# First stage of a decoder-layer kernel: the orders of all five engines written anew, Wo's guess totalled last

## The chip, the cores and the metric

One Trainium2 chip, one program on 8 cores. The time is device microseconds of the slowest core, the median of 3 executions. Each core takes 256 queries of one of four sequences; nothing is exchanged between the cores.

## The reference, cut to what matters

A decoder layer of three parts on x (4 x 512 x 1024): self-attention with quantised projections, cross-attention to a context of 64, and eight low-rank experts. The change touches only what comes before the scores of the self-attention:

```python
x = x + _L0_attn_ref(_layernorm(x), ln_w, ln_b, Wq, Wk, Wv, Wo)
...
normed = _layernorm(hidden_states, ln_w, ln_b)
q, k, v = (_bitlinear(normed, W) for W in (Wq, Wk, Wv))
q, k = _rope(q), _rope(k)
...
def _bitlinear(x, w): return einsum('...i,oi->...o', _act_quant(x), _weight_quant(w))
def _act_quant(x):
    scale = 127 / clip(max(abs(x), axis=-1), 1e-05)
    return clip(round(x * scale), -128, 127) / scale
def _weight_quant(w):
    scale = 1.0 / clip(mean(abs(w)), 1e-05)
    return clip(round(w * scale), -1.0, 1.0) / scale
```

A weight can be made into -1, 0, 1 only once the mean of |w| over the whole matrix is known, so Wq's last piece must have landed before any of it is multiplied.

## The kernel before, in words

The kernel has blocks one after the other, each with its five engines' instructions written out by hand, and a barrier between them. The first, `project`, is the one that the diff changes; `attend_and_finish` follows it. SP issues the loads (L280 to L290): x in four tiles of 128 tokens, Wk in rows (for its exact sum), Wv, Wk, then Wq in eight pieces of 512 KB, then Wo in eight. Waits are semaphores, and an engine takes its instructions strictly in the written order, so an instruction that waits holds all behind it on its engine.

- VectorE (DVE) takes the moments of token tiles 0 and 1 (`stats`, L82 and L89), multiplies by the weights of the norm (`weigh_centred`, L551), waits for ScalarE's moments of tiles 2 and 3 (L623), takes the root of all four tiles' variances (`ln_factors`, L555 to L560: one first guess and three steps of three small instructions), adds the bias (L563) and takes each token's largest (L572). It then clips the integers of Wv and Wk (`clip_integers`, L143), the 1024-column units of Wq (L143; two units also scaled here, L591), turns keys (`turn_keys`, L602 to L604), takes the low halves of values (L615), totals the guess of Wo into a step (`spacing`, L126 to L129), turns the four halves of the queries (L602 to L604), adds two of them (L679) and takes two low halves (L686).
- ScalarE (ACT) sums |W| (L417, L429, L435), lays the transposed tokens from PSUM into SBUF (`lay_act`, L385), scales four units of Wq (L389), takes high halves of values (L396), keys (L404) and queries (L414), and sums a row block of Wo, the guess (L479).
- GpSimd (POOL) scales Wv and Wk (`divide`, L492), makes the tokens integers (L488), scales two units of Wq (L495), adds the halves of keys and queries (L500, L511) and takes low halves (L505, L516).
- TensorE (PE) totals the partial sums over partitions (L301, L312), transposes the tokens (`transpose_act`, L323), multiplies keys and values (`project_kv`, L344: 8 products of 512 columns a tile) and queries (L367: 4 products for each of 8 units), and between these has products that nothing reads, to keep its clock up (`keep_warm`, L108).

On PE the order decides: the total of Wq stands ahead of the keys and values of tiles 0 and 1, those ahead of the transposes of tiles 2 and 3. On ACT `lay_act` of tiles 2 and 3 stands between the first and the second scaled unit of Wq. On DVE the step of Wo's guess stands ahead of all turns of the queries:

```python
            dve.wait_ge(totalled, GUESS_O + 1)
            dve.wait_ge(pos_o_in, 16)
            spacing(dve, ch, step_o[:], pos_o[:], guess[:], psW[:, GUESS_O:GUESS_O + 1], D * P)
            for i in range(HALF_TURNS):
                buf, at = turn_half(i)
```

Of the kernel before, what the change touches and what calls it, by code (L numbers as in the profile page):

```python
# [14 lines left out]
I32 = mybir.dt.int32  # L15
# [98 lines left out]
WARM_TOTAL, WARM_QUERIES, WARM_OUT = 5, 8, 10  # L114
# [43 lines left out]
def project(nc, a, keep):  # L158

    ctx = ExitStack()  # L160
    with ctx:
# [35 lines left out]
        moments = sb("moments", [P, QT, 3], F32)  # L197
# [24 lines left out]
        moment, act_stats = sem("moment"), sem("act_stats")  # L222
        tok_scale, q_magic = sem("tok_scale"), sem("q_magic")
# [69 lines left out]
        def _(pe):  # L293
# [10 lines left out]
            def total_q():  # L304
                pe.wait_ge(scaled[WK], 1)
                num = SUMS_ACT + 2
                for i in range(num):
                    if i < SUMS_ACT + 1:
                        pe.wait_ge(summed_q, i + 1)
                    else:  # L310
                        pe.wait_ge(summed_last, 1)
                    mm = pe.matmul(psW[:, TOTAL_Q:TOTAL_Q + 1], ones[:], wpart[:, i:i + 1], start=(i == 0), stop=(i == num - 1))  # L312
                    if i == SUMS_ACT - 1:
                        keep_warm(pe, WARM_TOTAL, psX[:, 0:2 * P], ones[:].bitcast(F16)[:, 0:P], ones[:].bitcast(F16))
                mm.then_inc(totalled, 1)

# [30 lines left out]
            total_q()  # L347
# [11 lines left out]
            for u in range(UNITS_Q):  # L359
                n, kp = divmod(u, KP)  # L360
                pe.wait_ge(limited[WQ], u + 1)
                if u == KP:
                    pe.wait_ge(kv_free, 1)
                    pe.wait_ge(cos_k, 1)
                for k in (2 * kp, 2 * kp + 1):
                    for t in range(QT):
                        mm = pe.matmul(psQ[2 * n + t], aT[:, k, t * P:(t + 1) * P],  # L367
                                       Wt[:, k, 2 * KV + n * S:2 * KV + (n + 1) * S], start=(k == 0), stop=(k == KC - 1))
                        if k == KC - 1:
                            mm.then_inc(q_full, 1)  # L370
# [10 lines left out]
        def _(act):  # L381
# [55 lines left out]
            def moments_of(t):  # L437
                act.wait_ge(x_in[t], 16)
                own = moments[:, t - QT]
                act.activation(junk[:, t % 2, :], xt[:, t, :], ACT.Copy, scale=-1.0 / D, accum_out=own[:, 0:1]).then_inc(moment, 1)  # L440
                act.wait_ge(moment, t - QT + 1)
                act.activation(junk[:, t % 2, :], xt[:, t, :], ACT.Square, bias=own[:, 0:1], accum_out=own[:, 1:2]).then_inc(act_stats, 1)
# [5 lines left out]
            moments_of(3)  # L448
# [4 lines left out]
            act.wait_ge(act_stats, QT)  # L453
# [7 lines left out]
            for i in range(3):  # L461
                sum_wq(i)
            lay_act(0)
            sum_wq(3)
            lay_act(1)
            sum_last_half()
            act.wait_ge(scaled[WQ], 1)
            for u in range(UNITS_Q):
                if u in SCALED_ON_ACT:
                    scale_unit(u)  # L470
                if u in (1, 2):
                    lay_act(QT + u - 1)
                if u == 3:
                    values_high(0)
            for t in range(1, NT):
                values_high(t)
# [8 lines left out]
        def _(pool):  # L485
# [31 lines left out]

            pool.wait_ge(raw_v_in, 16)
# [3 lines left out]
            for t in range(NT):  # L522
                to_integers(t)
            pool.wait_ge(scaled[WQ], 1)
            for u in SCALED_ON_POOL:
                scale_unit(u)
            for t in range(NT):
                turn_keys(t)
            keys_low()
            for i in range(QT):  # L530
                turn_queries(i)
            for i in range(HALF_TURNS):
# [4 lines left out]
        def _(dve):  # L537
# [1405 lines left out]
```

## Time and profile before

| | |
|---|---|
| median of 3 runs (lowest to highest) | 263.39 us (262.19 to 273.03) |
| the profiled execution | 263.3 us |
| span of its slowest core, core 6 | 261.5 us (8 cores: 256.3 to 261.5) |
| PE, DVE, ACT, POOL busy on it | 82%, 76%, 58%, 49% |
| the first instruction of DVE in the block that follows | starts 72.94 us into the span |

The trace is of core 6 unless another is named. Times start with the span; the first stage is the stretch to 72.94 us, and the rest of the span, 188.6 us, is `attend_and_finish`. Line numbers are those of the kernel before. A row of the timeline has the start, the time from the first start to the last end, the engine, the line, the operation, what it writes and reads, the count, and in brackets the idle time ahead of it with what ended it.

### The profile page before, as it was taken

How to read it: one execution, taken by the hardware profiler on the slowest of the kernel's cores; microseconds unless marked ns; L12 is line 12 of the kernel's file. 1: busy time of each engine (PE TensorE's matmuls, PEld its weight loads, DVE VectorE, ACT ScalarE, POOL GpSimd, SP SyncE). 2: the span in 40 equal slices, each digit the busy share in tenths (PEclk: the TensorE clock that was granted, in tenths of full speed). 3: DMA queues.
4: the chain of work that ended last, by engine and by line, in shares of the span. 5: the costliest groups of instructions: out<-in, count | busy, mean ns of one | idle time of the engine just before them, and what ended most of it. 6: DMA issues, size and time to landing. Idle time of an engine off the chain costs nothing.

```text
span 261.5 us, 5491 instructions; the slowest of 8 cores (256.3 to 261.5 us)
## 1 busy us (share of the span) xinstructions
PE 213.7 (82%) x2167; PEld 138.0 (53%) x2167; DVE 199.7 (76%) x397; ACT 151.3 (58%) x247; POOL 127.8 (49%) x154
## 2 busy tenths in 40 slices
PE   3701279999767868688999989699989999999984
PEld 1201264544333335465776656555889977564651
DVE  0749985486989999799996999667896744776774
ACT  1186681761526899995997796936327645433220
POOL 0002735125422499899377488342298966301140
PEclk9999999999999999999999999869999999999999
DMA  5999999100049932034442209875000000000004
GB/s 109 305 345 320 329 322 340 52 1 0 0 86 274 350 98 83 6 95 127 118 151 83 84 12 253 298 209 199 4 0 3 3 3 0 3 0 0 3 0 162
DMA packets 11612, 31.55 MB, mean 121 GB/s; under 512 B 4162, under 2 KB 4546, under 8 KB 10948
## 3 DMA queue, kind: packets, MB, share of 16 engines
q1 hardware_dynamic: 11008, 31.07, 38.2%
q8 instruction: 17, 0.28, 0.4%
q10 hardware_dynamic: 580, 0.14, 0.3%
q14 instruction: 7, 0.06, 0.1%
HBM read 30.14 MB, written 1.05 MB: 119 GB/s over the span
## 4 chain that ended last, share of the span: by engine, by line
PE 39%; DVE 19%; ACT 10%; issue 3%; DVEq 0%; ACTq 0%
PE a_psO L1119 9%; DVE a_nm L1600 5%; PE a_psM L1119 5%; DVE a_lo L1604 4%; ACT a_pt L1360 4%; PE a_psM L1145 3%; PE a_psM L1028 2%; ACT a_junk L1371 2%; PE a_psS L1056 2%; PE a_psC L1119 2%; PE a_psS L108 2%; PE a_psC L1088 2%; PE a_psS L1130 2%; DVE Wo L133 2%; ACT wq_hi L1365 1%
## 5 line engine op out<-in xcount | busy, mean ns | idle before, releaser
L1536 POOL TENSOR_TENSOR a_lo<-a_pt 128x512 f16<-128x512 f32 x40 | 48.4, 1228 | 26.4 <-ACT a_pt L1360 26.3
L1360 ACT ACTIVATE a_pt<-a_psS 128x512 f32<-128x512 f32 x64 | 36.6, 586 | 10.9 <-PE a_psS L1056 10.6
L1600 DVE TENSOR_REDUCE a_nm<-a_psM 128x1 f16<-128x512 f32 x60 | 39.6, 686 | 4.1 <-PE a_psM L1028 3.7
L1056 PE MATMUL a_psS<-a_st 97*128 97x512 f16 x64 | 24.4, 381 | 4.4 <-ACT a_pt L1360 4.4
L1073 PE MATMUL a_psO<-heads,a_lo 128*128 128x33 f16 x256 | 25.4, 178 | 1.9 <-issue 1.9
L1071 PE MATMUL a_psO<-heads,a_pt 128*128 128x33 f16 x256 | 25.5, 178 | 0.3 <-DVE xt L1612 0.3
L1072 PE MATMUL a_psO<-heads,a_pt 128*128 128x32 f16 x256 | 25.3, 177 | 0.0
L1028 PE MATMUL a_psM<-a_st 96*128 96x512 f16 x60 | 22.3, 379 | 3.1 <-DVE a_nm L1600 2.7
L1071 PEld LDWEIGHTS a_psO<-heads,a_pt 128*128 128x128 bf16 x256 | 21.8, 97 | 5.2 <-issue 0.7
L1072 PEld LDWEIGHTS a_psO<-heads,a_pt 128*128 128x128 bf16 x256 | 20.8, 97 | 4.0
L1073 PEld LDWEIGHTS a_psO<-heads,a_lo 128*128 128x128 f16 x256 | 20.6, 96 | 2.0 <-issue 2.0
L1604 DVE TENSOR_TENSOR a_lo<-a_pt 128x512 f16<-128x512 f32 x24 | 19.0, 817 | 0.0
L1404 ACT ACTIVATE a_st<-a_psS 128x512 f16<-128x512 f32 (+1 forms) x16 | 7.8, 489 | 15.2 <-PE a_psS L1190 11.1
L1344 ACT ACTIVATE a_st<-a_psT 96x1024 f16<-96x1024 f16 (+1 forms) x16 | 12.7, 792 | 5.1 <-PE a_psT L1019 5.1
L492 POOL TENSOR_SCALAR p_Wt<-p_raw_v,wr 128x2048 int16<-128x2048 f32 x1 | 2.0, 1972 | 24.2 <-DVE wr L585 24.2
L108 PE MATMUL a_psO<-heads,id 128*128 128x380 f16 x46 | 12.7, 325 | 1.3 <-DVE xt L1612 1.3
L1558 POOL TENSOR_TENSOR va<-va,seed 128x1 f32<-128x1 f32 x4 | 0.8, 188 | 26.1 <-DVE seed L1650 26.1
L1664 DVE TENSOR_TENSOR a_st<-a_psS,a_st 128x512 f16<-128x512 f32 (+1 forms) x16 | 8.8, 552 | 4.4 <-ACT a_st L1404 4.4
L323 PE MATMUL p_psT<-id,p_y 128*128 128x128 f32 x32 | 6.0, 350 | 7.2 <-POOL p_y L488 5.0
L1119 PE MATMUL a_psO<-a_zT_hi,wq_late_hi 128*128 128x128 f16 x64 | 10.9, 220 | 0.8 <-DVE a_lo L1679 0.8
L1119 PE MATMUL a_psO<-a_zT_hi,wq_late_lo 128*128 128x128 f16 x64 | 10.9, 219 | 0.0
L1119 PE MATMUL a_psO<-a_zT_lo,wq_late_hi 128*128 128x128 f16 x64 | 10.9, 219 | 0.0
(300 smaller groups left out, 671.5 us busy)
## 6 DMA issues: line engine op xcount, KB each, us to landing
p_raw_q<-wqT SPq DMA_DIRECT2D x8, 512.0 KB, 21.8
a_raw<-woT SPq DMA_DIRECT2D x8, 512.0 KB, 3.7
xt<-x SPq DMA_DIRECT2D x4, 512.0 KB, 8.9
Wo<-wo_nat SPq DMA_DIRECT2D x4, 512.0 KB, 21.3
a_raw<-wq SPq DMA_DIRECT2D x4, 512.0 KB, 7.2
a_pt<-wout SPq DMA_DIRECT2D x4, 512.0 KB, 8.2
a_raw<-wout SPq DMA_DIRECT2D x3, 512.0 KB, 12.4
p_nat_k<-wk_nat SPq DMA_DIRECT2D x1, 1024.0 KB, 13.0
```

The source lines that it names most:

```text
L108: pe.matmul(bank, lhs, rhs, start=True, stop=True)
L1028: pe.matmul(bank[:], st[0:96, g % ST_RING, 1 + pr, t * P:(t + 1) * P], st[0:96, g % ST_RING, 0, :], start=True, stop=True).then_inc(m_full, 1)
L1056: pe.matmul(psS[step % 2][:], st[0:97, g % ST_RING, 0, c * P:(c + 1) * P], st[0:97, g % ST_RING, 1 + pr, :], start=True, stop=True).then_i ...
L1071: pe.matmul(bank[:, t, :], pt_hi[h % 3][:, c, q], Vs[:, c, g, 0:DH + 1], start=(c == 0), stop=False)
L1072: pe.matmul(bank[:, t, 0:DH], pt_hi[h % 3][:, c, q], Vs[:, c, g, DH + 1:], start=False, stop=False)
L1073: mm = pe.matmul(bank[:, t, :], lo[:, h % 3, c, q], Vs[:, c, g, 0:DH + 1], start=False, stop=(c == NT - 1))
L1119: mm = pe.matmul(bank, l, r, start=(first and i == 0), stop=(last and i == len(terms) - 1))
L1344: act.activation(st[0:96, g % ST_RING, first:first + num, :].rearrange("p a q -> p (a q)"), psT[0:96, 0:num * S], ACT.Copy).then_inc(t_fre ...
L1360: act.activation(pt[:, h % 3, c, :], psS[step % 2][:], ACT.Exp).then_inc(s_free, 1)
L1536: ins = pool.tensor_tensor(lo[:, h % 3, c, :], pt[:, h % 3, c, :], pt_hi[h % 3][:, c, :], ALU.subtract)
L1600: dve.tensor_reduce(nm[:, g % 2, t, pr:pr + 1], bank_of(w)[0][:], AX.X, ALU.max, negate=True).then_inc(m_free, 1)
L1604: ins = dve.tensor_tensor(lo[:, h % 3, c, :], pt[:, h % 3, c, :], pt_hi[h % 3][:, c, :], ALU.subtract)
```

## The change

It rewrites `project` alone; SP's loads and `attend_and_finish` stay as they are. DVE takes the moments of tile 3 in place of ACT. The root of the variances is taken in two pairs of tiles, the first guess on DVE, the three steps of four small instructions each on POOL. On POOL the tokens of tiles 0 and 1 become integers ahead of Wv and Wk. On PE the transposes of tiles 0 and 1 go between the totals, the keys and values of tiles 0 and 1 and the transposes of tile 2 go ahead of the total of Wq, and the unread products are placed anew (5, 12 and 18 of 256 columns; the 8 ahead of the queries go). On ACT the lays of tile 2 go ahead of the scaled units, those of tile 3 behind the first one. The units of Wq are scaled on other engines (POOL 1 and 4, ACT 0, 3, 7, 5, DVE 2 and 6), both of DVE's in a row, and clipped and multiplied in a new order. Wo's guess is made into a step behind the queries' turns.

```diff
-WARM_TOTAL, WARM_QUERIES, WARM_OUT = 5, 8, 10
+WARM_FIRST, WARM_KEYS, WARM_REST, WARM_OUT = 5, 12, 18, 10
...
-        SCALED_ON_POOL = (1, 5)
-        SCALED_ON_DVE = (2, 6)
-        SCALED_ON_ACT = tuple(u for u in range(UNITS_Q) if u not in SCALED_ON_POOL + SCALED_ON_DVE)
-        KEYS_AT = (1, 3)
+        SCALED_ON_ACT, SCALED_ON_POOL, SCALED_ON_DVE = (0, 3, 7, 5), (1, 4), (2, 6)
+        LIMITED = (2, 1, 0, 6, 3, 7, 4, 5)
+        MULTIPLIED = (2, 1, 0, 3), (6, 7, 4, 5)
...
             total(TOTAL_V, [wsum[:, 0:1]])
+            fill(WARM_FIRST)
+            transpose_act(0)
             pe.wait_ge(summed_k, 1)
             total(TOTAL_K, [wsum[:, 1:2]])
-            for t in range(QT):
-                transpose_act(t)
+            transpose_act(1)
+            fill(WARM_KEYS)
...
-            total_q()
             pe.wait_ge(lnw_read, 1)
             pe.wait_ge(limited[WK], 1)
             pe.wait_ge(limited[WV], 1)
             project_kv(0)
             project_kv(1)
-            for t in range(QT, NT):
-                transpose_act(t)
+            transpose_act(2)
+            fill(WARM_REST)
+            total_q()
+            transpose_act(3)
             pe.wait_ge(ln_read, 1)
-            for t in range(QT, NT):
-                project_kv(t)
-            keep_warm(pe, WARM_QUERIES, psX[:], Wt[:, 0, 0:P], Wt[:, 0, 0:S])
...
+            project_kv(2)
+            project_kv(3)
+            project_q(0)
+            pe.wait_ge(cos_k, 1)
+            project_q(1)
             pe.wait_ge(guessed_o, 1)
             total(GUESS_O, [wsum_o[:, 0:1]])
-            pe.wait_ge(kv_free, NT)
+            pe.wait_ge(cos_k, NT)
...
             moments_of(2)
-            moments_of(3)
...
+            def refine_factors(i):
+
+                own = slice(2 * i, 2 * i + 2)
+                r_, t_, v_ = rs[:, own], tmp[:, own], va[:, own]
+                pool.wait_ge(seeded, i + 1)
+                for n in range(3):
+                    links.link(pool.tensor_tensor(t_, r_, r_, ALU.mult))
+                    links.link(pool.tensor_tensor(t_, t_, v_, ALU.mult))
+                    links.link(pool.tensor_scalar(t_, t_, -0.5, 1.5, ALU.mult, ALU.add))
+                    ins = pool.tensor_tensor(r_, r_, t_, ALU.mult)
+                    if n < 2:
+                        links.link(ins)
+                ins.then_inc(factors, 1)
...
+            for u in SCALED_ON_DVE:
+                scale_unit(u)
+            for u in LIMITED[0:3]:
+                clip_unit(u)
+            values_low(2)
+            clip_unit(LIMITED[3])
+            turn_keys(2)
...
+            turn_queries(0)
+            turn_queries(1)
+            turn_queries(2)
+            add_turned(2)
+            turn_queries(3)
+            add_turned(3)
...
+            queries_low(1)
             dve.wait_ge(totalled, GUESS_O + 1)
             dve.wait_ge(pos_o_in, 16)
             spacing(dve, ch, step_o[:], pos_o[:], guess[:], psW[:, GUESS_O:GUESS_O + 1], D * P)
...
+            queries_low(3)
```

TensorE, around the total of Wq. p_psW takes the totals, p_psA keys and values (L344, now L348), p_psT0 and p_psT1 the transposes, p_psX the unread products. Before:

```order
L323 MATMUL p_psT1<-id32,p_y 128x128 x3
L312 MATMUL p_psW<-p_wpart,ones 128x1 [waits p_summed_q,p_scaled1]
L312 MATMUL p_psW<-p_wpart,ones 128x1 [waits p_summed_q] x3
L108 MATMUL p_psX<-ones 128x256 x5
L312 MATMUL p_psW<-p_wpart,ones 128x1 [waits p_summed_q]
L312 MATMUL p_psW<-p_wpart,ones 128x1 [waits p_summed_last]
L344 MATMUL p_psA<-p_Wt,p_aT 128x512 [waits p_limited2,p_t_free,p_limited1,p_lnw_read]
```

TensorE, the same stretch now:

```order
L108 MATMUL p_psX<-ones 128x256 x12
L348 MATMUL p_psA<-p_Wt,p_aT 128x512 [waits p_limited2,p_t_free,p_limited1,p_lnw_read]
L348 MATMUL p_psA<-p_Wt,p_aT 128x512 x7
L348 MATMUL p_psA<-p_Wt,p_aT 128x512 [waits p_t_free]
L348 MATMUL p_psA<-p_Wt,p_aT 128x512 x7
L325 MATMUL p_psT0<-id32,p_y 128x128 [waits p_t_free,p_q_magic]
L325 MATMUL p_psT0<-id32,p_y 128x128 x3
L325 MATMUL p_psT1<-id32,p_y 128x128 [waits p_t_free]
L325 MATMUL p_psT1<-id32,p_y 128x128 x3
L108 MATMUL p_psX<-ones 128x256 x18
L312 MATMUL p_psW<-p_wpart,ones 128x1 [waits p_summed_q,p_scaled1]
```

The sixteen products of keys and values, eight transposes and eighteen unread products have moved ahead of Wq's total.

ScalarE, from the sum of Wq's last half piece (p_wpart) to the last unit of Wq that it scales (p_Wt from p_raw_q); p_aT takes the lays. Before:

```order
L435 ACTIVATE p_junk,p_wpart<-p_raw_q 128x512 [waits p_summed_q,p_raw_q_in7]
L389 ACTIVATE p_Wt<-p_raw_q,wr 128x2x512 [waits p_scaled0]
L385 ACTIVATE p_aT<-p_psT0 128x4x128 [waits p_t_full]
L385 ACTIVATE p_aT<-p_psT1 128x4x128 [waits p_t_full]
L385 ACTIVATE p_aT<-p_psT0 128x4x128 [waits p_t_full]
L385 ACTIVATE p_aT<-p_psT1 128x4x128 [waits p_t_full]
L389 ACTIVATE p_Wt<-p_raw_q,wr 128x2x512
```

ScalarE, the same stretch now:

```order
L437 ACTIVATE p_junk,p_wpart<-p_raw_q 128x512 [waits p_summed_q,p_raw_q_in7]
L398 ACTIVATE heads<-p_psA,p_sx 128x8x32 [waits p_kv_full]
L393 ACTIVATE p_aT<-p_psT0 128x4x128 [waits p_t_full]
L393 ACTIVATE p_aT<-p_psT1 128x4x128 [waits p_t_full]
L446 ACTIVATE p_Wt<-p_raw_q,wr 128x2x512 [waits p_scaled0]
L393 ACTIVATE p_aT<-p_psT0 128x4x128 [waits p_t_full]
L393 ACTIVATE p_aT<-p_psT1 128x4x128 [waits p_t_full]
L398 ACTIVATE heads<-p_psA,p_sx 128x8x32 [waits p_kv_full]
L446 ACTIVATE p_Wt<-p_raw_q,wr 128x2x512
```

The lays of tile 2 have moved ahead of the first scaled unit; one pair of lays is left between the first and the second.

VectorE, the end of the block: turns of the queries (p_turn_c, p_turn_s) and the step of Wo's guess (p_guess). Before:

```order
L126 TENSOR_SCALAR p_guess<-p_psW 128x1 [waits p_pos_o_in,p_totalled]
L127 TENSOR_SCALAR step_o<-pos_o_rows,p_guess 128x8 [waits p_dve_links]
L128 TENSOR_SCALAR step_o<-step_o 128x8 [waits p_dve_links]
L129 TENSOR_SCALAR step_o<-step_o 128x8 [waits p_dve_links]
L602 SCALAR_TENSOR_TENSOR p_turn_c<-p_psT0,p_sx_q,p_cs 128x512 [waits p_q_full]
```

VectorE, the same end now:

```order
L651 TENSOR_TENSOR p_turn_c<-p_turn_c,p_turn_s 128x512 [waits p_cos_done]
L729 TENSOR_TENSOR heads<-p_turn_c,heads 128x16x32 [waits p_hi_done]
L126 TENSOR_SCALAR p_guess<-p_psW 128x1 [waits p_pos_o_in,p_totalled]
L127 TENSOR_SCALAR step_o<-pos_o_rows,p_guess 128x8 [waits p_dve_links]
L128 TENSOR_SCALAR step_o<-step_o 128x8 [waits p_dve_links]
L129 TENSOR_SCALAR step_o<-step_o 128x8 [waits p_dve_links]
L729 TENSOR_TENSOR heads<-p_turn_c,heads 128x16x32 [waits p_hi_done]
```

The wait for Wo's total has moved from ahead of the queries' turns to between the last two low halves.

## Rows read from the trace of the kernel before

**Rows 1.** Spans and granted clock of the cores: the slowest.

```profile
core 6: 261.5 us, clock 0.987
```

**Rows 2.** Timeline of DVE, 40 to 73 us: start, us, engine, line, work.

```profile
40.88 0.16 DVE L584 TENSOR_SCALAR wm<-p_psW 128x1 f32<-128x1 f32 x1 [2.20 <-PE p_psW L312]
...
42.53 1.61 DVE L143 TENSOR_SCALAR p_Wt<-p_Wt 128x1024 f16<-128x1024 int16 x2 [1.02 <-ACT p_Wt L389]
44.32 0.48 DVE L602 SCALAR_TENSOR_TENSOR p_turn_c<-p_psA,p_sx_k,p_cs 128x256 f32<-128x256 f32 x1 [0.18 <-PE p_psA L344]
...
45.24 0.74 DVE L591 TENSOR_SCALAR p_Wt<-p_raw_q,wr 128x1024 int16<-128x1024 f32 x1
46.02 0.83 DVE L143 TENSOR_SCALAR p_Wt<-p_Wt 128x1024 f16<-128x1024 int16 x1
50.47 0.43 DVE L143 TENSOR_SCALAR p_Wt<-p_Wt 128x1024 f16<-128x1024 int16 x1 [3.62 <-ACT p_Wt L389]
...
56.43 1.26 DVE L615 SCALAR_TENSOR_TENSOR heads<-p_psA,p_sx,heads 128x256 f16<-128x256 f32 x3
60.96 0.16 DVE L126 TENSOR_SCALAR p_guess<-p_psW 128x1 f32<-128x1 f32 x1 [3.27 <-PE p_psW L301]
...
66.26 1.55 DVE L679 TENSOR_TENSOR p_turn_c<-p_turn_c,p_turn_s 128x512 f32<-128x512 f32 x1
...
71.81 0.69 DVE L686 TENSOR_TENSOR heads<-p_turn_c,heads 128x512 f16<-128x512 f32 x1 [0.28 <-ACT heads L414]
72.94 0.48 DVE L1595 MEMSET a_st<- 1x512 f16 x1 [0.44 <-PEq L161]
```

**Rows 3.** Busy time by stretch: us, then PE, PEld, DVE, ACT, POOL, clock, DMA.

```profile
40.88:72.50 31.62, 29.39 (x134) 13.58 (x132) 22.90 (x51) 15.06 (x19) 12.81 (x11) 1.00 0.18 63
```

**Rows 4.** Timeline of PE, 38 to 73 us.

```profile
38.98 1.23 PE L108 MATMUL p_psX<-ones 128*128 128x256 f16 x5
...
40.71 5.73 PE L344 MATMUL p_psA<-p_Wt,p_aT 128*128 128x512 f16 x16
46.27 1.04 PE L323 MATMUL p_psT<-id,p_y 128*128 128x128 f32 x8
...
48.55 3.62 PE L344 MATMUL p_psA<-p_Wt,p_aT 128*128 128x512 f16 x16
...
60.78 3.61 PE L108 MATMUL p_psA<-p_Wt 128*128 128x512 f16 x16
...
69.31 2.76 PE L108 MATMUL p_psT<-p_Wt 128*128 128x512 f16 x12 [1.47 <-DVE p_turn_s L604]
```

**Rows 5.** Timeline of PE on core 2: its first keys and values.

```profile
40.11 4.81 PE L344 MATMUL p_psA<-p_Wt,p_aT 128*128 128x512 f16 x16
```

**Rows 6.** Timeline of ACT, 38 to 47 us.

```profile
38.67 0.19 ACT L435 ACTIVATION_READ_ACCUMULATOR p_junk<-p_raw_q 128x1 f32 x1
...
46.91 1.09 ACT L385 ACTIVATE p_aT<-p_psT 128x512 f16<-128x512 f32 x2 [4.48 <-PE p_psT L323]
```

**Rows 7.** Timeline of POOL: two places of the first stage, one near the end.

```profile
41.34 2.52 POOL L495 TENSOR_SCALAR p_Wt<-p_raw_q,wr 128x1024 int16<-128x1024 f32 x2 [1.38 <-DVE wr L585]
...
59.34 2.13 POOL L505 TENSOR_TENSOR heads<-p_turn_c,heads 128x1024 f16<-128x1024 f32 x1 [2.02 <-ACT heads L404]
...
250.04 0.19 POOL L1564 TENSOR_SCALAR part<-part 128x1 f32<-128x1 f32 x1
250.31 0.19 POOL L1565 TENSOR_TENSOR rest<-rest,part 128x1 f32<-128x1 f32 x1
```

**Rows 8.** Timeline of DVE, 9 to 34 us.

```profile
9.74 1.29 DVE L82 BATCH_NORM_STATS2 p_bn<-xt 128x6 f32<-128x512 f32 x2 [1.20 <-DMA xt<-x]
...
16.81 0.17 DVE L623 TENSOR_SCALAR p_mv<-p_moments 128x2 f32<-128x2 f32 x1 [3.04 <-ACT p_junk L442]
...
19.27 2.47 DVE L551 SCALAR_TENSOR_TENSOR p_y<-xt,p_mv,p_psA 128x1024 f32<-128x1024 f32 x2
...
32.27 1.26 DVE L563 SCALAR_TENSOR_TENSOR p_y<-p_y,p_rs,p_psA 128x1024 f32<-128x1024 f32 x1
```

More of the change, by code:

```diff
@@ L196, in project @@
         held = sb("held", [P, 1], F32)
-        moments = sb("moments", [P, QT, 3], F32)
+        moments = sb("moments", [P, 3], F32)
         rs = sb("rs", [P, NT], F32)
@@ L345, in project_kv, with project_q @@
                 mm.then_inc(kv_full, 1)
-            total_q()
+            def project_q(n):
+                units = MULTIPLIED[n]
+                for u in units:
+                    pe.wait_ge(limited[WQ], LIMITED.index(u) + 1)
+                    kp = u % KP
+                    for k in (2 * kp, 2 * kp + 1):
+                        for t in range(QT):
+                            mm = pe.matmul(psQ[2 * n + t], aT[:, k, t * P:(t + 1) * P], Wt[:, k, 2 * KV + n * S:2 * KV + (n + 1) * S],
+                                           start=(k == 2 * (units[0] % KP)), stop=(k == 2 * (units[-1] % KP) + 1))
+                            if u == units[-1] and k % 2 == 1:
+                                mm.then_inc(q_full, 1)
             pe.wait_ge(lnw_read, 1)
@@ L438, in moments_of, with scale_unit @@
                 act.wait_ge(x_in[t], 16)
[L439 to L442, printed above, removed]
+                act.activation(junk[:, 0, :], xt[:, t, :], ACT.Copy, scale=-1.0 / D, accum_out=moments[:, 0:1]).then_inc(moment, 1)
+                act.wait_ge(moment, 1)
+                act.activation(junk[:, 1, :], xt[:, t, :], ACT.Square, bias=moments[:, 0:1], accum_out=moments[:, 1:2]).then_inc(act_stats, 1)
+            def scale_unit(u):
+                act.activation(as_integers(unit_out(u)), unit_in(u), ACT.Copy, scale=wr[:, WQ:WQ + 1]).then_inc(rounded_act, 1)
             act.dma_start(lnr[:, 0, :], a["ln_w"].unsqueeze(0)).then_inc(ln_in, 16)
@@ L460, in _ @@
             add_pair(nat_k[:], wsum[:, 1:2]).then_inc(summed_k, 1)
-            for i in range(3):
-                sum_wq(i)
             lay_act(0)
+            sum_wq(0)
+            lay_act(1)
+            sum_wq(1)
+            sum_wq(2)
+            values_high(0)
             sum_wq(3)
-            lay_act(1)
             sum_last_half()
+            values_high(1)
+            lay_act(2)
             act.wait_ge(scaled[WQ], 1)
[L468 to L476, printed above, removed]
+            scale_unit(0)
+            lay_act(3)
+            values_high(2)
+            scale_unit(3)
+            values_high(3)
+            scale_unit(7)
+            scale_unit(5)
             act.wait_ge(nat_o_in[0], 16)
@@ L521, in _ @@
             divide(WK, raw_k[:], Wt[:, :, 0:KV])
-            for t in range(NT):
-                to_integers(t)
+            to_integers(2)
+            to_integers(3)
             pool.wait_ge(scaled[WQ], 1)
-            for u in SCALED_ON_POOL:
-                scale_unit(u)
-            for t in range(NT):
+            scale_unit(1)
+            turn_keys(0)
+            scale_unit(4)
+            for t in range(1, NT):
                 turn_keys(t)
-            keys_low()
             for i in range(QT):
                 turn_queries(i)
+            keys_low()
             for i in range(HALF_TURNS):
```

141 lines of the change are left out of this document (67 added, 74 removed).

## The prediction

> **What bounds the kernel now.** I looked first at the spans of the cores: core 6 is the slowest, with 261.5 us [rows 1]; the profiled execution took 263.3, so 1.8 us lie around the span, and the median of the runs, 263.39, is 0.1 above it. All sums below are made against 263.3 on core 6. The change ends where the second block begins, at 72.94 us [rows 2]. The rest of the span is 188.6 us of untouched instructions behind a barrier, so what counts is when the last engine reaches that barrier; I take it that the rest then follows as it does now.
>
> Second, the timeline of DVE, because its last low half runs from 71.81 to 72.50 and ends the stage; PE's last unread product ends at 72.07 [rows 2, 4]. Read it from the root of Wq's mean, at 40.88. From there to 72.50 are 31.62 us, of which DVE is busy 22.90 [rows 3]. The idle 8.72 us lie at named places [rows 2]: 1.02 for ACT's first scaled unit, 0.18 for PE's keys, 3.62 for ACT's second scaled unit, 3.27 for the total of Wo's guess, 0.28 for ACT's last high half; 0.35 are scraps.
>
> Third, ACT and PE, for who makes those waits. ACT is late with the second unit because it stands behind the lays of tiles 2 and 3, and ACT idles 4.48 us for their transposes [rows 6], which PE has behind the sixteen products of keys and values, 40.71 to 46.27 [rows 4]. The wait of 3.27 is a matter of order alone: PE totals Wo's guess behind all queries' products, and DVE stands at it although the first queries' products come ahead of the others.
>
> Last, PE's clock. The sixteen products at 48.55 take 3.62 us, 0.216 from start to start when the last one's latency of about 0.16 is left out; the sixteen at 40.71 take 5.73, that is 5.57 in starts. With 0.427 for a slow product (twice as long) and 0.216 for a fast one, ten were slow: PE ran them at its lower level, 1.2 GHz, and rose to 2.4 at about 45.0 [rows 4]. The clock column reads 1.00 all through [rows 3], so the starts are what tells it.
>
> **The change part by part.** *To the clip of Wk's integers.* Before, DVE is past it at 32.27 [rows 8]. The wait for ACT's moments goes (3.04), and so does the wait of 1.20 for tile 1, beside which tile 0's weighing now stands. From 16.81 to 19.27 DVE takes 2.46 us for thirteen small instructions, two that copy moments and eleven of the root; six stay, two of them in a second pair, for about 0.9: minus 1.6. Tile 3's moments come in: 1.29 and a combining step, 1.6. Two additions of the bias move ahead, 2 x 1.26 = 2.5. A wait for tile 3 to land I put at 0.5, from 0 to 1.5. Sum: 32.27 - 3.04 - 1.20 - 1.6 + 1.6 + 2.5 + 0.5 = 31.0. The three root steps on POOL are twelve instructions, 0.27 from start to start [rows 7], 3.3 a pair; the first pair is wanted by DVE about four microseconds after its first guess (a weighing and tile 3's moments lie between), the second much later, so their cost is nothing; without that cover it is 3.3.
>
> *To the root of Wq.* PE begins the sixteen products at 31.2. They are free to start 9.5 us sooner, but PE has not been at work long: I take the 5.6 of before again. Bounds: 3.5 with the clock already up (16 x 0.216), 6.8 with none of them fast (16 x 0.427). Then eight transposes at 0.109 (1.04 with the last one's latency [rows 4]), 0.9; eighteen unread products, half of the 0.213 that five take now (1.23 in all), 1.9, from 1.9 to 3.8; the six partial totals at 0.213, 1.3, which now run one behind the other. 31.2 + 5.6 + 0.9 + 1.9 + 1.3 + 0.2 = 41.1 for the root, against 40.88. So the total, which cannot come before ACT's last partial sum at 38.86 [rows 6], is no sooner than it was: what PE gains ahead it spends on products and fills that now stand in front. Ends: 39.2 with the clock up at the keys, 44 to 45 with it down through fills and totals.
>
> *From the root to the end, DVE.* Of the 22.90 busy microseconds, one turn of keys (44.32 to 45.24, 0.92), two low values (0.42 each [rows 2]) and two small constants (0.24) now stand before the root: 20.9 are left, with 0.35 of scraps 21.25. The waits of 3.62 and 3.27 go: the lays of tile 2 are ahead of the root, and the guess of Wo is summed by ACT and totalled by PE while DVE turns queries. The wait of 1.02 is filled by a turn of keys and DVE's own two units.
>
> What comes instead is the meeting with POOL. At 50.47 a clip takes 0.43 alone [rows 2]. Beside POOL's scaled units two take 1.61, and one beside a key addition 0.83 [rows 2, 7]. The new order sets DVE's two scaled units and first clips, some 2.9 us of work, beside two units and two key additions of POOL's, and an addition of queries beside the low keys (2.13 on POOL). I add 1.2, three clashes of 0.4; bounds 0 and 5.
>
> 41.1 + 21.25 + 1.2 = 63.6, against 72.50: 8.9 us sooner.
>
> The Trainium skill, SBUF — State Buffer, "Who interferes with whom", says that DVE and GpSimd share one pair of ports as an exclusive lock, and that the later one waits until the other's whole instruction is over. The trace agrees at 46.02, where the clip ends a clip's length behind POOL's addition. By that rule the clashes would cost their upper bound rather than 1.2.
>
> *The same stretch on PE.* Behind the last total, at 41.0, PE has eight transposes (0.9), sixteen products of keys and values (3.5), 32 of queries (6.9), Wo's total (0.3) and 16 + 16 + 12 unread products (9.5): 21.1 us, and about 0.6 of waits for lays. End at 62.7, or 2.8 behind DVE's last turn [rows 4], which stands some 3.7 before DVE's end (an addition, two low halves, the step of Wo): 62.7 again. So PE comes 0.9 before DVE. A faster DVE alone would win little more: the unread products, hidden today, are next in line.
>
> The forecast is 263.3 - 8.9 = 254.4 us.
>
> **The rivals.** *Ports.* If each POOL instruction in DVE's stretch holds it up in full, 2 x 1.26 + 2 x 0.73 + 2.13 = 6.1 in place of 1.2 (0.73 is the lone addition of keys, estimated from 2.13 for four times the columns with a fixed part): 4.9 later, 259.3. For it: the 1.61 and 1.55 [rows 2]. Against: today's 22.90 holds such clashes already, and POOL's instructions are often the ones that give way.
>
> *The total held by fills.* If the clock stays low through keys, fills and totals: 6.8 + 1.7 + 3.8 + 1.3 in place of 9.7, 3.9 later: 258.3. For it: PE ran low to 45.0 today though it was seldom idle from 38.98. Against: today the rise comes 4.3 us after the first product of keys, and on core 2 sixteen products took 4.81 [rows 5], five slow. The reverse, a clock up before the keys, gives the root at 39.2 and PE's end at 60.8: 1.9 sooner, 252.5; with no clash 251.3.
>
> *Given back later.* The second block's loads could start sooner and still wait for the same thing. Against: its instructions stand behind the barrier, and DMA is 18% busy from the root on [rows 3], so nothing of the first stage's loads is left to meet. If half were given back: 258.9.
>
> *Slower: the clock low to the end of the stage.* PE's queue from the keys on is 108 products of 512 columns, 16 transposes and 18 fills. At the low level each of the 108 costs 0.21 more; sixteen are counted as mostly slow already. Then: root at 45.0, and behind it 1.7 + 6.8 + 13.7 + 0.5 + 18.8 = 41.5, end at 86.6 against 72.5: 14.1 later, 277.4. It decides from the point where about 42 products more than ten are slow (8.9 / 0.21), that is, if the clock is still low some 24 us into the keys. Nothing in the trace shows that: at 48.55 and at 60.78 all run at 0.216 [rows 4].
>
> **How the numbers follow.** Forecast 0.67; ports 0.11; total held by fills 0.10; early clock 0.05; given back 0.04; slower 0.03. About 2%, 5.3 us, is what a measurement of this kernel can tell from no change: faster is under 258.1. The forecast and the early clock count as faster (0.72), as do a third of the ports and half of the fills with smaller sizes (0.03 and 0.05) and a part of what is given back (0.02): 0.82. The rest of these is the same, 0.15; slower 0.03. The range reaches from 251.2, early clock and no clash, to 258.6, where the held total and most of the ports' case lie in.
>
> **What would show it.** Right, if in the profile after the second block's first DVE instruction starts at about 64 in place of 72.94, DVE shows no wait over 1.5 us behind the root of Wq, the root comes within a microsecond of 40.88, and PE runs without a gap from the last total to its last unread product. The steps are wrong if the root comes after 43 (the fills), if clips and scaled units behind it take over 1 us each (the ports), or if the rest of the span is longer than 188.6 by over a microsecond. The forecast falls if PE's products of the queries start at 0.427, or if DVE waits anew for a unit of Wq or for a product of the queries.

## The result, and the profile after

The changed kernel takes 253.48 us in the median of 4 runs; the kernel before, run beside it, takes 263.67. The ratio is 0.9629, with a 95% interval from 0.9586 to 0.9673: faster, by 10.2 us between the medians. (Of each four runs the longest, 266.89 and 273.03, is a slow one, the first with the cores of one die at a lower granted clock, and is not in the ratio.) The forecast was 254.4.

The profiled execution took 253.01 us. First the spans of its cores, which answer to [rows 1]:

```profile
core 1: 250.7 us, clock 0.986
...
core 6: 249.8 us, clock 0.986
```

The slowest core is now core 1, so the rows that follow are of core 1 where those of before are of core 6; what is compared is also given as a mean over the eight cores, read from their timelines. VectorE (DVE), the answer to [rows 2, 8]; columns as there:

```profile
15.93 2.60 DVE L585 SCALAR_TENSOR_TENSOR p_y<-p_y,p_rs,p_psA 128x1024 f32<-128x1024 f32 x2 [0.16 <-POOL p_rs L532]
...
30.33 1.30 DVE L143 TENSOR_SCALAR p_Wt<-p_Wt 128x2048 f16<-128x2048 int16 x2
...
40.14 0.16 DVE L608 TENSOR_SCALAR wm<-p_psW 128x1 f32<-128x1 f32 x1 [1.76 <-PE p_psW L312]
...
41.31 2.07 DVE L612 TENSOR_SCALAR p_Wt<-p_raw_q,wr 128x1024 int16<-128x1024 f32 x2
43.30 2.46 DVE L143 TENSOR_SCALAR p_Wt<-p_Wt 128x1024 f16<-128x1024 int16 x3
45.68 0.47 DVE L638 SCALAR_TENSOR_TENSOR heads<-p_psA,p_sx,heads 128x256 f16<-128x256 f32 x1
...
55.13 2.51 DVE L651 TENSOR_TENSOR p_turn_c<-p_turn_c,p_turn_s 128x512 f32<-128x512 f32 x1
57.57 0.74 DVE L628 SCALAR_TENSOR_TENSOR p_turn_c<-p_psA,p_sx_q,p_cs 128x512 f32<-128x512 f32 x1
...
61.04 0.14 DVE L126 TENSOR_SCALAR p_guess<-p_psW 128x1 f32<-128x1 f32 x1
...
61.77 0.68 DVE L729 TENSOR_TENSOR heads<-p_turn_c,heads 128x512 f16<-128x512 f32 x1
62.88 0.48 DVE L1644 MEMSET a_st<- 1x512 f16 x1 [0.43 <-PEq L161]
```

Read it from the bottom. The second block begins at 62.88 (72.94 before), 0.43 behind the last low half, as it did. Between the root of Wq's mean, at 40.14, and that row no bracket names an idle time: the waits of 3.62 and 3.27 are gone, and DVE is busy 22.07 of 22.31 us, as the stretch that answers to [rows 3] shows (us, then PE, PEld, DVE, ACT, POOL, clock, DMA):

```profile
40.14:62.45 22.31, 21.29 (x102) 9.61 (x100) 22.07 (x44) 13.36 (x15) 13.92 (x11) 1.00 0.34 115
```

TensorE (PE), the answer to [rows 4]:

```profile
29.06 2.77 PE L108 MATMUL p_psX<-ones 128*128 128x256 f16 x12
31.73 4.30 PE L348 MATMUL p_psA<-p_Wt,p_aT 128*128 128x512 f16 x16
35.86 1.04 PE L325 MATMUL p_psT<-id,p_y 128*128 128x128 f32 x8
36.74 2.13 PE L108 MATMUL p_psX<-ones 128*128 128x256 f16 x18
38.70 1.40 PE L312 MATMUL p_psW<-p_wpart,ones 128*128 128x1 f32 x12
...
47.79 1.04 PE L359 MATMUL p_psT<-p_Wt,p_aT 128*128 128x512 f16 x4 [0.59 <-DVE p_Wt L143]
...
52.37 3.61 PE L108 MATMUL p_psA<-p_Wt 128*128 128x512 f16 x16
55.82 6.21 PE L108 MATMUL p_psT<-p_Wt 128*128 128x512 f16 x28
```

The first sixteen products of keys and values take 4.30 us (5.73 before): read by their starts as in the prediction, three of them ran at the lower level, 1.2 GHz, where ten did before. One wait is left behind the last total, 0.59 us for a unit that DVE clips, and the unread products end at 55.82 + 6.21 = 62.03, 0.42 ahead of DVE. ScalarE (ACT) and GpSimd (POOL), the answers to [rows 6, 7]:

```profile
37.30 0.19 ACT L437 ACTIVATION_READ_ACCUMULATOR p_junk<-p_raw_q 128x1 f32 x1
...
40.53 1.15 ACT L446 ACTIVATE p_Wt<-p_raw_q,wr 128x1024 int16<-128x1024 f32 x1 [1.70 <-DVE wr L609]
```

```profile
40.59 1.12 POOL L500 TENSOR_SCALAR p_Wt<-p_raw_q,wr 128x1024 int16<-128x1024 f32 x1 [3.96 <-DVE wr L609]
...
42.81 1.80 POOL L500 TENSOR_SCALAR p_Wt<-p_raw_q,wr 128x1024 int16<-128x1024 f32 x1
...
54.97 2.13 POOL L510 TENSOR_TENSOR heads<-p_turn_c,heads 128x1024 f16<-128x1024 f32 x1
```

ACT's last partial sum of Wq is ready at 37.49, yet the root comes at 40.14: the eighteen unread products and the six totals (twelve records) on PE stand between. The two POOL rows of one instruction, 1.12 and 1.80, show POOL held up too where it meets DVE.

Means over the eight cores, in us from the start of the span, where no range is given. "Rest" is the span less the start of the second block. The last column counts the cores on which the granted clock fell to 0.5 (1.2 GHz) between 145 and 175 us, well behind the change.

| kernel | first product of keys | root of Wq | root to second block, all cores | second block begins | rest | late fall, cores |
|---|---|---|---|---|---|---|
| before | 40.33 | 40.50 | 31.1 to 32.3 | 72.27 | 186.55 | 4 |
| changed | 30.80 | 39.12 | 22.7 to 22.8 | 61.87 | 187.45 | 7 |
| e1_b_guess_last | 40.40 | 40.58 | 28.6 to 30.3 | 69.84 | 186.20 | 4 |
| e2_b_keys_first | 37.17 | 44.76 | 24.4 | 69.16 | 186.59 | 2 |
| e3_a_guess_first | 30.82 | 39.03 | 25.2; 26.4 to 26.5 on four cores | 64.87 | 187.19 | 5 |
| e4_a_no_rest | 30.66 | 37.72 | 22.7; 23.2 on core 2 | 60.51 | 186.28 | 4 |
| e5_a_no_key_fills | 30.63 | 40.59 | 22.7 to 22.8 | 63.34 | 187.22 | 7 |
| e6_a_steps_six | 33.97 | 42.25 | 22.7 to 22.8 | 65.01 | 186.93 | 5 |
| e7_a_klow_late | 30.93 | 39.23 | 22.4 | 61.66 | 186.61 | 3 |
| e8_a_best | 30.84 | 38.02 | 22.4; 22.5 to 22.9 on three cores | 60.54 | 186.29 | 3 |
| e9_a_pool_small | 30.84 | 39.01 | 21.4 | 60.45 | 186.97 | 4 |

So the first stage gives 72.27 - 61.87 = 10.4 us back, and the rest takes 0.9 more. Behind the root every core of the changed kernel takes the same 22.75, and so it does in e5 and e6, however late the root: what comes ahead of the root is passed on whole.

### The profile page after: what moved, and what is told of

Read it like the earlier page. It is cut to its first block, busy times and chain, and to the rows that moved or that the text cites. A ratio compares the mean times of both kernels' runs of the same rounds, so it can differ in the third digit from the quotient of the medians.

```text
span 250.7 us, 5554 instructions; the slowest of 8 cores (246.7 to 250.7 us)
## 1 busy us (share of the span) xinstructions
PE 214.6 (86%) x2189; PEld 138.4 (55%) x2189; DVE 201.0 (80%) x394; ACT 148.7 (59%) x243; POOL 133.1 (53%) x178
## 4 chain that ended last, share of the span: by engine, by line
PE 41%; DVE 19%; ACT 11%; issue 3%; DVEq 0%; ACTq 0%
PE a_psO L1168 10%; DVE a_nm L1649 5%; PE a_psM L1168 5%; DVE a_lo L1653 4%; ACT a_pt L1409 4%; PE a_psM L1194 3%; PE a_psM L1077 3%; PE a_psS L1105 2%; ACT a_junk L1420 2%; PE a_psC L1168 2%; PE a_psC L1137 2%; DVE Wo L133 2%; PE a_psS L108 2%; ACT wq_hi L1414 1%; PE a_psS L1239 1%
## 5 line engine op out<-in xcount | busy, mean ns | idle before, releaser
L1077 PE MATMUL a_psM<-a_st 96*128 96x512 f16 x60 | 22.9, 393 | 2.8 <-DVE a_nm L1649 2.3
L1105 PEld LDWEIGHTS a_psS<-a_st 97*128 97x128 f16 x64 | 7.2, 113 | 7.1 <-ACT a_pt L1409 5.9
L1168 PE MATMUL a_psO<-a_zT_hi,wq_lo 128*128 128x128 f16 x64 | 10.9, 219 | 0.0
```

The source lines that it names most:

```text
L1077: pe.matmul(bank[:], st[0:96, g % ST_RING, 1 + pr, t * P:(t + 1) * P], st[0:96, g % ST_RING, 0, :], start=True, stop=True).then_inc(m_full, 1)
L1105: pe.matmul(psS[step % 2][:], st[0:97, g % ST_RING, 0, c * P:(c + 1) * P], st[0:97, g % ST_RING, 1 + pr, :], start=True, stop=True).then_i ...
L1168: mm = pe.matmul(bank, l, r, start=(first and i == 0), stop=(last and i == len(terms) - 1))
```

## The experiments

Ratios are to the kernel before, run beside it on the same chip, with 95% intervals. Kernels with b in the name start from the kernel before, those with a from the changed one.

**The guess of Wo alone.** The kernel before with the step of Wo's guess set ahead of the last low half:

```diff
-            dve.wait_ge(totalled, GUESS_O + 1)
-            dve.wait_ge(pos_o_in, 16)
-            spacing(dve, ch, step_o[:], pos_o[:], guess[:], psW[:, GUESS_O:GUESS_O + 1], D * P)
             for i in range(HALF_TURNS):
...
                 if low_on_dve(i):
+                    if i == HALF_TURNS - 1:
+                        dve.wait_ge(totalled, GUESS_O + 1)
+                        dve.wait_ge(pos_o_in, 16)
+                        spacing(dve, ch, step_o[:], pos_o[:], guess[:], psW[:, GUESS_O:GUESS_O + 1], D * P)
```

> The kernel before with one edit: the step of Wo's guess stands behind the queries' turns, ahead of the last low half. Theory (the unread products are next in line): DVE's wait of 3.27 goes, but PE's 44 unread products behind Wo's total then end last, about 70.4, so the second block begins at about 70.9 in place of 72.94 on the slowest core: 2.1 us gained, about 261.4. Rival (DVE alone sets the end): the whole 3.3 us, about 260.2.

Measured: 260.21 us, ratio 0.9916 (0.9884 to 0.9948); the second block begins 2.4 sooner. Core 1, PE's last unread products and DVE's last rows:

```profile
64.02 6.21 PE L108 MATMUL p_psT<-p_Wt 128*128 128x512 f16 x28
```

```profile
62.06 0.98 DVE L676 TENSOR_TENSOR p_turn_c<-p_turn_c,p_turn_s 128x512 f32<-128x512 f32 x1
...
68.05 0.68 DVE L687 TENSOR_TENSOR heads<-p_turn_c,heads 128x512 f16<-128x512 f32 x1
70.66 0.48 DVE L1596 MEMSET a_st<- 1x512 f16 x1 [1.92 <-PEq L161]
```

DVE is done at 68.73 and PE at 70.23: on every core the unread products took over the end, and the full 3.3 was not to be had. The theory held. That the time is the rival's 260.2 says nothing for the rival: the kernel before took 262.19 beside it, and the ratio stands for 2.2 us.

**The order of PE and ACT alone.** The kernel before with the keys and values of tiles 0 and 1 and the transposes of tile 2 ahead of Wq's total, and the lays of tile 2 ahead of the first scaled unit; the guess of Wo stays where it was.

```diff
-            total_q()
             pe.wait_ge(lnw_read, 1)
...
             project_kv(1)
-            for t in range(QT, NT):
-                transpose_act(t)
+            transpose_act(2)
+            total_q()
+            transpose_act(3)
...
             sum_last_half()
+            lay_act(2)
...
-                if u in (1, 2):
+                if u == 2:
                     lay_act(QT + u - 1)
```

> The kernel before with the new orders of PE and ACT around Wq's total alone: keys and values of tiles 0 and 1 and the transposes of tile 2 ahead of the total, the lays of tile 2 ahead of the first scaled unit, those of tile 3 behind it. Theory (the order pays only because DVE is done sooner with what stands ahead): the sixteen products start no sooner than 38, the root comes at 46 to 47 in place of 40.9, the wait of 3.62 for ACT's unit goes, and the block ends 1 to 3 us later, 264.5 to 266.5. Rival (the order of PE and ACT is the gain by itself): the wait of 3.62 goes and the root stays, about 260.

Measured: 259.78 us, ratio 0.9889 (0.9853 to 0.9925). My theory, slower by 1 to 3, fell. The root came 4.3 later in the mean, where it said 5 to 6, and from the root to the second block the mean shrank by more than that, from 31.8 to 24.4 us. DVE of core 3:

```profile
45.34 0.16 DVE L585 TENSOR_SCALAR wm<-p_psW 128x1 f32<-128x1 f32 x1 [6.76 <-PE p_psW L312]
...
46.99 1.66 DVE L143 TENSOR_SCALAR p_Wt<-p_Wt 128x1024 f16<-128x1024 int16 x2 [1.03 <-ACT p_Wt L389]
...
58.60 0.16 DVE L126 TENSOR_SCALAR p_guess<-p_psW 128x1 f32<-128x1 f32 x1 [0.38 <-PE p_psW L301]
```

The wait for ACT's second unit is gone, and the one for Wo's total is down from 3.27 to between 0.38 and 0.45 on every core, though the guess still stands ahead of all turns. So both waits of [rows 2] had a cause in common: keys, values and transposes stood on PE between the total and what DVE waited for. The second has another cure, as e1 shows: there the guess's new place alone takes it away, and leaves 3.35 for ACT's unit on core 1. What PE's order and ACT's order do singly was not tried.

**The guess put back.** The changed kernel with the step of Wo's guess ahead of the queries' turns again:

```diff
+            dve.wait_ge(totalled, GUESS_O + 1)
+            dve.wait_ge(pos_o_in, 16)
+            spacing(dve, ch, step_o[:], pos_o[:], guess[:], psW[:, GUESS_O:GUESS_O + 1], D * P)
             turn_queries(0)
...
             queries_low(1)
-            dve.wait_ge(totalled, GUESS_O + 1)
-            dve.wait_ge(pos_o_in, 16)
-            spacing(dve, ch, step_o[:], pos_o[:], guess[:], psW[:, GUESS_O:GUESS_O + 1], D * P)
```

> The changed kernel with the step of Wo's guess back ahead of the queries' turns. Theory: DVE comes to it at 50.7 and waits to 52.6 for PE's total, 1.8 us, and the end moves by as much: about 255.3. Rival (the wait costs what it cost before): 3.3 us, about 256.8. Second rival (hidden): no difference, 253.5.

Measured: 256.41 us, ratio 0.978 (0.9735 to 0.9825); the second block begins 3.0 later than in the changed kernel. One row of DVE on core 6, then PE's closing products on core 6 and on core 0:

```profile
52.75 0.16 DVE L126 TENSOR_SCALAR p_guess<-p_psW 128x1 f32<-128x1 f32 x1 [1.77 <-PE p_psW L301]
```

```profile
61.95 4.45 PE L108 MATMUL p_psT<-p_Wt 128*128 128x512 f16 x12 [2.32 <-DVE p_turn_s L630]
```

```profile
60.32 2.76 PE L108 MATMUL p_psT<-p_Wt 128*128 128x512 f16 x12 [2.31 <-DVE p_turn_s L630]
```

A wait of 1.77 comes back on DVE, as the theory had it, but the end moves by more than that, 2.5 on every core. In the changed kernel the step's four instructions (61.04 to 61.77 on core 1) fill time in which ACT writes its last high half; ahead of the turns their 0.7 us are added to the wait, and at the end DVE waits for that half instead (0.52 on core 0). PE stands idle 2.3 us for the late turns, and on four of the eight cores its granted clock then reads 0.5, the last twelve products take 4.45 in place of 2.76, and PE ends the stage: 26.4 from the root in place of 25.2. Placing the guess is worth 3.0 us in the new order, 2.5 of it on every core and the rest, in the mean, from PE's clock.

**No fills ahead of Wq's total.**

```diff
-            fill(WARM_REST)
```

> The changed kernel without the eighteen unread products ahead of Wq's total. Theory (the total is held by fills): the last partial sums are in at 37.5, the total follows at 37.9, the root at about 38.2 in place of 40.1, and the rest follows 1.5 to 2 us sooner, the clock staying up: 251.5 to 252. Rival (the fills keep the clock): the clock falls, products of keys and values of tiles 2 and 3 start 0.427 apart, 255 or more.

Measured: 250.46 us, ratio 0.9547 (0.9501 to 0.9593). PE of core 0:

```profile
31.19 3.61 PE L348 MATMUL p_psA<-p_Wt,p_aT 128*128 128x512 f16 x16 [0.40 <-DVE p_Wt L143]
35.04 1.09 PE L325 MATMUL p_psT<-id,p_y 128*128 128x128 f32 x8 [0.23 <-POOL p_y L492]
35.97 0.73 PE L312 MATMUL p_psW<-p_wpart,ones 128*128 128x1 f32 x6
...
37.83 0.61 PE L312 MATMUL p_psW<-p_wpart,ones 128*128 128x1 f32 x4 [0.43 <-ACT p_junk L436]
38.77 1.07 PE L325 MATMUL p_psT<-id,p_y 128*128 128x128 f32 x8 [0.34 <-ACT p_aT L392]
39.68 3.62 PE L348 MATMUL p_psA<-p_Wt,p_aT 128*128 128x512 f16 x16
```

The totals now wait for ACT's sums and not the other way about; the root and the second block both come 1.4 sooner, and the next sixteen products still take 3.62, so the gaps did not lower the clock here. The theory held, with 1.4 for its 1.5 to 2; this and e8 are the fastest versions of all that do the whole computation. On one core of eight, core 2, the clock fell at 37.7.

**No fills ahead of the keys.** The opposite end:

```diff
-            fill(WARM_FIRST)
...
-            fill(WARM_KEYS)
```

> The changed kernel without the five and the twelve unread products ahead of the first keys. Times by the start of the second block, mean over the cores: 72.3 before, 61.9 in the changed kernel. Theory (these fills bring the clock up for the keys): eight to ten of the first sixteen products are slow again, 5.1 us from first to last start in place of 3.7, the root and the end come 1.4 us later: 63.3, about 253.5. Rival (the transposes do it): 61.9, no difference to the changed kernel.

Measured: 253.60 us, ratio 0.9662 (0.9631 to 0.9692); root and second block 1.5 later. PE of core 3:

```profile
31.14 6.14 PE L346 MATMUL p_psA<-p_Wt,p_aT 128*128 128x512 f16 x16 [2.46 <-DVE p_Wt L143]
```

From the first to the last start of the sixteen the mean over the cores is 5.47 us, against 3.70 with the fills. These seventeen fills pay for themselves; the eighteen of e4 don't.

**Twice the root steps.** Six steps in place of three, for each pair:

```diff
-                for n in range(3):
+                for n in range(6):
...
-                    if n < 2:
+                    if n < 5:
```

> The changed kernel with six root steps in place of three on POOL, 3.3 us more a pair (they have converged before, so the result is that of three). Theory (the steps are only just hidden: DVE waits 0.16 for them now): DVE waits 3.4 at the first addition of the bias, the keys, the root and the end move by 3 us: 65, about 255. Rival (the root is set by Wq's last piece, so that the front has slack): under 1 us.

Measured: 256.23 us, ratio 0.9756 (0.9728 to 0.9785). DVE of core 4:

```profile
18.63 2.60 DVE L585 SCALAR_TENSOR_TENSOR p_y<-p_y,p_rs,p_psA 128x1024 f32<-128x1024 f32 x2 [3.48 <-POOL p_rs L532]
```

The wait, 0.16 at most before, becomes 3.48 here, and keys, root and second block all move by 3.1 to 3.2 in the mean. Three steps are just hidden. The three added ones were paid nearly in full (3.3 us a pair), so a fourth alone would be too: the front of the stage has no slack to hide it.

**Low keys later.** POOL takes the low keys behind the first low half of the queries:

```diff
-            keys_low()
...
                     queries_low(i)
+                if i == 0:
+                    keys_low()
```

> The changed kernel with POOL's low keys behind its first low half of the queries, so that DVE's first addition of queries meets an instruction of 1.2 us and not one of 2.1. Theory (ports, and PE's unread products next in line): the addition takes about 1.5 in place of 2.51, DVE ends 1.0 sooner, but PE's last product stands 0.4 before DVE's end, so the block ends 0.4 sooner: 61.5. Rival (DVE alone sets the end): 60.9.

Measured: 252.46 us, ratio 0.9609 (0.9584 to 0.9633); the second block begins 0.2 sooner. DVE of core 5:

```profile
55.45 1.54 DVE L652 TENSOR_TENSOR p_turn_c<-p_turn_c,p_turn_s 128x512 f32<-128x512 f32 x1
...
59.45 1.64 DVE L730 TENSOR_TENSOR heads<-p_turn_c,heads 128x512 f16<-128x512 f32 x1
```

The addition falls from 2.51 to 1.54, and DVE's first low half rises from 0.68 to 1.64: it now runs beside POOL's second low half (58.95 to 60.55), which the moved keys have put later. The meeting moved along. So the theory's 1.5 came, and its end did not: DVE ends 0.2 sooner in the mean and not 1.0, still 0.1 behind PE, and the block begins 0.2 sooner, not 0.4.

**Fewer fills and late low keys together.**

```diff
-WARM_FIRST, WARM_KEYS, WARM_REST, WARM_OUT = 5, 12, 18, 10
-WARM_PROJECT = (16, 12)
+WARM_FIRST, WARM_KEYS, WARM_REST, WARM_OUT = 5, 12, 8, 10
+WARM_PROJECT = (8, 12)
```

with the edit of e7.

> The changed kernel with three edits: 8 unread products ahead of Wq's total in place of 18, 8 in each of the two closing groups in place of 16, and the low keys late as in the run before. Theory: the root 1.2 to 1.4 sooner, the end 1.0 sooner again and no longer held by PE: the second block at 59.5, ratio to the kernel before about 0.951. Rival (the closing products keep the clock up for the second block): the block starts there but the rest is longer by 1 us or more.

Measured: 250.72 us, ratio 0.9556 (0.9514 to 0.9597), the same as e4 within the intervals. The second block begins at 60.54, not at 59.5. PE of core 0:

```profile
54.88 4.45 PE L108 MATMUL p_psT<-p_Wt 128*128 128x512 f16 x12 [2.19 <-DVE p_turn_s L631]
```

The root comes 1.1 sooner and the stretch behind it is 22.4, as in e7: the two edits of e7 and fewer fills add up, and the closing fills taken out add nothing, since DVE still ends last. They even cost: PE then stands idle for 2.19 us, and on three cores the closing twelve run at the lower clock, as in e3, which puts up to 0.5 on that stretch.

**POOL's work made small.** The price of meeting POOL, by itself:

```diff
-pool.tensor_scalar(as_integers(unit_out(u)), unit_in(u), wr[:, WQ:WQ + 1], 0.0, ALU.mult, ALU.add).then_inc(rounded_pool, 1)
+pool.tensor_scalar(as_integers(unit_out(u))[:, :, 0:32], unit_in(u)[:, :, 0:32], wr[:, WQ:WQ + 1], 0.0, ALU.mult, ALU.add).then_inc(rounded_pool, 1)
```

and the additions and low halves of the keys cut in the same way. What is left out of these results stands at zero, so this kernel does not compute the layer.

> The changed kernel, in which POOL's two scaled units, its four additions of keys and its low keys work on 64, 16 and 64 of their columns (the rest of these results is left out; zeros are put there at the start of the program). Theory: between the root of Wq and its last low half DVE loses to POOL about 0.7 at its two scaled units (1.99 from start to start in place of 1.32), 1.4 at its first three clips (2.38 in place of 1.0) and 1.1 at the addition of queries beside the low keys (2.44 in place of 1.3), 3.2 in all: its last low half ends about 19.3 us behind the root on the slowest core in place of 22.3. PE's unread products don't move, so they end last, and the second block begins only 0.2 to 0.6 sooner, at 61.3 to 61.7 as a mean over the cores in place of 61.87; time 252.9 to 253.3. Rival, the prediction's own term: three clashes of 0.4, so that DVE ends 21.1 behind the root, at PE's end. Second rival, POOL alone gives way and DVE's lengths come from their operands: DVE ends 22.3 behind the root as now, and clips and units keep their lengths.

Measured: 251.21 us, ratio 0.9582 (0.9532 to 0.9631). DVE and PE of core 1:

```profile
40.44 1.41 DVE L616 TENSOR_SCALAR p_Wt<-p_raw_q,wr 128x1024 int16<-128x1024 f32 x2
41.76 1.09 DVE L143 TENSOR_SCALAR p_Wt<-p_Wt 128x1024 f16<-128x1024 int16 x3
42.76 0.48 DVE L642 SCALAR_TENSOR_TENSOR heads<-p_psA,p_sx,heads 128x256 f16<-128x256 f32 x1
...
52.10 1.60 DVE L655 TENSOR_TENSOR p_turn_c<-p_turn_c,p_turn_s 128x512 f32<-128x512 f32 x1
53.62 0.74 DVE L632 SCALAR_TENSOR_TENSOR p_turn_c<-p_psA,p_sx_q,p_cs 128x512 f32<-128x512 f32 x1
...
57.83 0.68 DVE L733 TENSOR_TENSOR heads<-p_turn_c,heads 128x512 f16<-128x512 f32 x1
60.70 0.48 DVE L1648 MEMSET a_st<- 1x512 f16 x1 [2.18 <-PEq L161]
```

```profile
54.07 6.21 PE L108 MATMUL p_psT<-p_Wt 128*128 128x512 f16 x28
```

Start to next start, two units fall from 1.99 to 1.32, three clips from 2.38 to 1.00, the addition from 2.44 to 1.52, which is 2.97 of it. With the root at 39.26, DVE ends 19.26 behind it where it was 22.31: the work that POOL leaves out here costs DVE 3.05 us in the changed kernel. Meetings with what POOL still does, the queries' additions and low halves, are not in that. That part of the theory held. The other part missed: the second block begins 1.4 sooner, not 0.2 to 0.6, because PE's products also wait for DVE's clips (the 0.59 at 47.79 is gone) and its end moves up by 0.9 against the root. Still PE ends last, at 60.28 against DVE's 58.51.

## Why the prediction held, and which of its steps did not

The forecast was 1.4 above the profiled execution: the second block begins 1.16 sooner than forecast (62.88 for 64.04), the rest is 187.8 for 188.6 on the slowest core, and 2.3 in place of 1.8 lies around the span. In the mean over the cores the first stage gave back 10.4, not 8.9, and the block behind it took 0.9 of that again, which the forecast had put at nothing. That the forecast lies within 1 us of the median is in part the luck of two misses that pull against each other.

- **The clip at 31.0.** It ended at 30.33 + 1.30 = 31.63 on core 1. PE starts the keys at 31.73 there and at 30.80 in the mean, for a predicted 31.2. That the first pair's root steps cost nothing is right to 0.16 us, the wait that they leave on core 1; e6 shows the price without cover.
- **Sixteen products at 5.6: this step failed.** They took 4.13 to the next instruction. The step carried the slow products over from the kernel before, on the ground that PE had not been at work long; but twelve fills, ending at 31.83, now run straight into them. Without the fills the 5.5 came back (e5). What these fills give was left out of the sum.
- **The root at 41.1.** It came at 40.14 on core 1 and at 39.12 in the mean, which is the 39.2 of the early clock, a rival that had 0.05. Transposes (0.88), fills (1.96) and totals (1.44) are as sized; from the first product to the root it is 8.4 for a predicted 9.9, and the whole difference is the products. That rival's 252.5 lies 0.5 from the profiled execution, 253.01, the forecast 1.4: it deserved a far larger chance. That fills and totals hold the root up when ACT is long done was right: e4 takes 1.4 off by leaving the eighteen out.
- **From the root to DVE's end, 22.45.** It was 22.31. The 1.2 for ports was a net term, and e9 lets it be checked: 19.26 is left without POOL's large work, so by the difference the 21.25 carried over from before already held some 2.0 us of meetings, and the new order has 3.05, 1.06 more. The term came out, its parts did not: what was put as three clashes of 0.4 are 0.67 at the units, 1.38 at the clips and 0.92 at the addition. Two single instructions, the second unit with 1.20 us and the second clip with 1.26, even pass the 1 us that was named as the sign of the ports. The rival that put the whole of POOL's instructions on top (4.9) fell.
- **The wait of 3.27 as a matter of order alone: this step failed.** I traced the wait of 3.62 through ACT's lays to PE, and put that of 3.27 down to the guess's place. e2 left the guess where it was and lost the first and all but 0.38 to 0.45 of the second. The split matters for anyone who takes half of the change: the guess alone gives 2.4, the order of PE and ACT alone 3.1, the whole change, with its faster front, 10.4. In the mean, root to second block is 31.8 before, 29.3 with e1, 24.4 with e2 and 22.7 with all of it.
- **PE 0.9 ahead of DVE.** 0.42. The 0.6 of waits for lays did not come, but 0.59 for a clipped unit did, so PE was not without a gap behind the last total, as it should have been. That the unread products are next in line is shown twice, by e1 and e9.
- **The rest stays.** On average it grew by 0.9; by an estimate 0.7 of this goes with a fall of the clock far behind the change (below).

By the Trainium skill, SBUF — State Buffer, "Who interferes with whom", where DVE and GpSimd both want the ports they share, the later one waits out the other's whole instruction. The trace agrees: the low keys end at 54.97 + 2.13 = 57.10, and the addition that begins 0.16 behind their start ends at 57.64, 0.54 behind them, where this addition takes 0.69 when it comes first. There it is POOL's low half that grows, to 1.62 from the 1.16 that one takes before, at 68.98 (e2, core 3):

```profile
66.49 0.69 DVE L680 TENSOR_TENSOR p_turn_c<-p_turn_c,p_turn_s 128x512 f32<-128x512 f32 x1
```

```profile
66.58 1.62 POOL L517 TENSOR_TENSOR heads<-p_turn_c,heads 128x512 f16<-128x512 f32 x1 [0.55 <-ACT heads L414]
```

The bound of 5 that the prediction hung on the rule did not come: it put the whole length of five POOL instructions on top, while the later one pays only what is left of the other's, POOL is at times the later one (1.80 at 42.81), and some 2.0 of such meetings were in the old sum already. The clip at 46.02 that the prediction reads by the rule ends 0.28 behind POOL's addition, which ends at 46.57: not a whole clip of 0.43, as the addition above is not a whole 0.69.

## What to carry to other kernels

When two waits on one engine go back to a third engine's queue, look for one order that ends both before pricing them apart; take one edit alone on the chip if the sum rests on the split. Products that nothing reads have a price and a yield at each place: ahead of work that is ready they pay (e5), ahead of something that others wait for they cost most of their length (1.4 of 1.96 us, e4), and taking them out where PE then idles gives back part of the gain (e8). And where a duration is carried over from the kernel before, ask what now stands directly ahead of it.

## What the runs showed of the hardware that was not expected

After an idle time of 2.2 to 2.3 us on PE the granted clock fell to 0.5, the lower level, on some cores and not on others of the same execution: in e3 the twelve closing products took 4.45 behind 2.32 idle (core 6) and 2.76 behind 2.31 (core 0).

Second, in the block behind the change the granted clock falls to 0.5 for a while on some cores. A stretch of the changed kernel on core 0, then on core 1 (columns as in [rows 3]):

```profile
156.00:163.00 7.00, 6.37 (x56) 3.45 (x55) 5.41 (x13) 4.75 (x12) 3.24 (x1) 1.00 0.67 193
```

```profile
156.00:163.00 7.00, 5.50 (x70) 2.96 (x67) 5.21 (x17) 5.15 (x16) 1.43 (x3) 0.76 0.59 201
```

Over the 88 core records of the eleven profiled executions, the 48 with a fall between 145 and 175 us have a rest of 187.6 in the mean, the other 40 one of 185.8: a fall goes with 1.8 us. Before had it on four cores, the changed kernel on seven, and 3/8 of 1.8 is 0.7 of the 0.9 by which the rest grew, an estimate. On core 1, where it falls at 159.4, PE is busy 1.80 of 3.00 us from 157 to 160; on core 0 it is busy 1.79 of 3.00 from 154 to 157, and the clock stays at 1.00. What sets the fall off was not tried.
